# One transformer block on eight cores: the attention state laid out chunk by chunk, its mask applied after the scan, and another order of the stages on all five engines

## The chip, the cores and the metric

The program runs on the 8 cores of one Trainium2 chip. Each core has five engines with a queue of instructions of its own: TensorE (PE; its weight loads are shown apart as PEld), VectorE (DVE), ScalarE (ACT), GpSimd (POOL) and SyncE (SP, which here starts every transfer). Engines wait for one another through semaphores only. The metric is the device time of the slowest core, in microseconds (us); lower is better.

## What is computed

Sixteen batch elements, two to a core, pass through one block of width 256 with 512 tokens each:

```python
h = _layernorm(x) * (1 + ca) + sa                 # sa, ca, ga, sb, cb, gb come from c
x = x + ga * attn(h, Wq, Wk, Wv, Wg, Wgt, Wo)
h = _layernorm(x) * (1 + cb) + sb
x = x + gb * ffn(h, W_r, W_k, W_v, mu_r, mu_k)
```

The attention is a chunked gated linear one, with 16 heads of 16 columns and chunks of 64 tokens (8 chunks):

```python
bc = cumsum(g);  B = bc[..., -1:]
A = (q @ k.T) * where(tril, exp(bc_i - bc_j), 0)  # inside a chunk
kv = (k * exp(B - bc)).T @ v                      # what one chunk adds to the state
o_cross = (q * exp(bc)) @ S;  S = exp(B) * S + kv # from chunk to chunk
out = (silu(g_gate) * rmsnorm(A @ v + o_cross)) @ Wo
```

The second half is `r * (relu(xk @ W_k)**2 @ W_v)`, where `xr` and `xk` mix a token with the one before it and `r = sigmoid(xr @ W_r)`.

## The kernel before

Each core holds both of its elements (e = 0 and 1) in SBUF at once, columns on the partitions in two halves of 128, or tokens on the partitions in 4 tiles of 128. PSUM gives each element four banks. The work is cut into some 45 named stages, such as `queries(e)` or `exponents(e, u)`. There is no scheduler at run time: `stage_orders()` holds one list of (stage, element) for each engine, written out by hand, and `walk` issues the stages in that order. A name such as `("head_norm", 1), 0` is part 1 of the stage for element 0. A stage has a piece on each engine that takes part in it, and the pieces find one another through semaphores; an engine works strictly in the order of its list, so a stage that waits holds up all behind it on that engine.

The course of a core, by times of the profiled execution:

- 0 to 16 us: loads, first normalisation of both elements, and dummy matmuls (`keep_clock`) on PE.
- 16 to 44: the projections. Each is three passes over a rounded operand and its rest (`h_hi`, `h_lo`; `modulate1` on DVE makes them, `round_weights` those of the weights). DVE also makes the decays (`decay_parts`).
- 44 to 62: preparation. `key_tokens` turns the keys, ACT squares them, DVE scales them (`key_scale`, into `k_dec`), `chunk_products` forms `kv` of all chunks in PSUM, `chunk_states` runs the recurrence, `raw_gates` forms the gates.
- 62 to 95: the attention loop, 8 units u for each element (half u // 4, tile u % 4). On PE a turn is `cross(u)`, `exponents(u+1)`, `attend(u)`, `scores(u+1)`, the two elements by turns; ACT and DVE turn the scores into `probs`.
- 95 to 135: `head_norm`, `attention_out`, `add_input`, second normalisation (`norm2_stats`, `norm2`, `modulate2`), `token_shift` (half 0 on DVE, half 1 on POOL), `mix`, then `ffn_keys`, `receptance` and `ffn_out` on PE, with `relu`, `sigmoid`, `ffn_squares` and `split_operand` (a rounded copy on ACT, its rest on DVE) between them. POOL's `gated_outputs` multiplies W_o and W_v by an element's gates, and `split_weights` n = 0, 1, 2 makes rounded parts of W_r and of the two gated W_v.

The state: `chunk_products` leaves `kv` of 32x32 blocks, each of two heads, in PSUM. `chunk_states(e, 0)` on DVE copies them out in two operations, times `head_block`, the mask that keeps the two 16x16 blocks of a head with itself. `chunk_states(e, 1)` is one scan over (half, column, chunk), the chunk innermost, since the scan runs along the last axis. Its result `state` has that layout, and `cross` takes a chunk's 32 columns from it with a step of 8 numbers, 32 bytes, as weights of a 32x32 matmul:

```python
state = each("state", [P, HALVES, 32, CHUNKS])
mm(place(e, t, q, c), state[e][rows, half, :, n - 1], q_dec[e][half][rows, chunk_cols(t, c)],
   start=True, stop=False)
```

The functions that the diff touches:

## Time and profile before

| | |
|---|---|
| median of 3 runs | 135.86 us |
| lowest, highest | 135.5, 138.09 us |
| profiled execution, its own time | 137.03 us |
| its span on the slowest core (core 6) | 135.5 us |
| spans of the 8 cores | 132.9 to 135.5 us |
| busy on core 6: PE, DVE, ACT, POOL | 119.9, 89.1, 79.7, 28.6 us |
| mean granted TensorE clock of the cores | 0.92 to 0.96 of 2.4 GHz |

The span goes from the first to the last instruction of a core. The time is 1.5 us above it, for the last stores and what lies around the program. All rows come from one execution on core 6; the profile records each fp32 matmul as two, and a duration of PE is modelled, so the distance from one start to the next is the better price there. "idle before <-" names what an engine waited for.

### The profile page before, as it was taken

The page shows a single profiled execution, that of the slowest core. Times are in us where ns is not written, and L with a number is a line of the kernel's source. Part 1 is how long each engine was busy: PE and PEld are TensorE (multiplying, and loading weights), DVE is VectorE, ACT ScalarE, POOL GpSimd, SP SyncE. Part 2 cuts the span into 40 slices and gives each one's busy share as a digit, 9 for nine tenths or more (in the row PEclk, how much of TensorE's full clock was granted, in tenths as well). Part 3 has the DMA queues.
Part 4 walks back from the last instruction along what each step waited for, and adds up shares of the span by engine and source line. Part 5 has one row for each costly group of instructions (what it writes and reads, how often), then busy time and mean ns, then how long its engine had stood idle before and what let it go on. Part 6 is the DMA issues. An engine that isn't in the chain of part 4 may idle for free.

```text
span 135.5 us, 4363 instructions; the slowest of 8 cores (132.9 to 135.5 us)
## 1 busy us (share of the span) xinstructions
PE 119.9 (89%) x1589; PEld 79.3 (59%) x1591; DVE 89.1 (66%) x192; ACT 79.7 (59%) x149; POOL 28.6 (21%) x57
## 2 busy tenths in 40 slices
PE   0999499999999579899997999999999899999980
PEld 0355278889986366841554545455674644758970
DVE  5556991779488558982453574238367799899672
ACT  4737869986396878972862444974503606647600
POOL 5655500000000000330000000388940020300070
PEclk9999779999999856856999999999999999999999
DMA  1899888993966400000004700000000000000026
GB/s 16 186 277 314 239 246 265 330 359 119 338 111 100 70 10 0 7 5 0 5 19 123 195 6 5 0 5 5 5 0 0 0 2 0 0 0 0 7 77 232
DMA packets 10773, 12.46 MB, mean 92 GB/s; under 512 B 1952, under 2 KB 7680, under 8 KB 10752
## 3 DMA queue, kind: packets, MB, share of 16 engines
q1 hardware_dynamic: 10752, 12.18, 31.8%
q8 instruction: 13, 0.21, 0.6%
q14 instruction: 8, 0.07, 0.2%
HBM read 5.79 MB, written 1.05 MB: 50 GB/s over the span
## 4 chain that ended last, share of the span: by engine, by line
PE 67%; DVE 10%; issue 8%; DMA 6%; ACT 3%; SPq 2%; DVEq 1%; ACTq 0%
PE ps L830 13%; PE ps L1070 8%; PE ps L1006 7%; DMA x_buf<-in_L_attn_x 6%; PE ps L1030 4%; PE ps L1040 4%; PE ps L916 4%; PE ps L991 4%; PE ps L1081 3%; PE ps L898 3%; PE ps L882 3%; PE ps L1109 3%; PE ps L1060 2%; PE ps L974 2%; PE ps L1055 2%
## 5 line engine op out<-in xcount | busy, mean ns | idle before, releaser
L1336 DVE TENSOR_TENSOR x_buf<-ps,x_buf 128x512 f32<-128x512 f32 x16 | 11.1, 691 | 16.8 <-PE ps L1006 16.8
L742 ACT ACTIVATE x_buf<-ps,kv_scale_log 128x512 f32<-128x512 f32 x16 | 11.0, 685 | 12.8 <-PE ps L991 12.8
L816 PE MATMUL ps<-chunk_keep 128*128 128x512 bf16 x34 | 10.5, 467 | 3.5 <-DVE chunk_keep L1146 3.5
L1006 PE MATMUL ps<-q_masked,k_buf 64*64 64x256 f32 x128 | 11.1, 417 | 0.9 <-issue 0.9
L592 POOL TENSOR_TENSOR h_buf<-late,h_buf 128x512 f32<-128x512 f32 x2 | 2.6, 1307 | 40.2 <-ACT chunk_decay L731 40.2
L630 ACT ACTIVATE arg_rhs<-mask_rhs,head_bias 128x512 bf16<-128x512 bf16 x16 | 10.8, 710 | 0.0
L816 PEld LDWEIGHTS ps<-chunk_keep 128*128 128x128 bf16 x35 | 3.9, 114 | 9.1 <-issue 7.1
L1040 PE MATMUL ps<-x_buf,v_pairs 64*32 64x64 f32 x512 | 7.4, 223 | 0.0
L1040 PEld LDWEIGHTS ps<-x_buf,v_pairs 64*32 64x32 f32 x512 | 4.8, 106 | 4.3 <-issue 4.3
L573 POOL TENSOR_TENSOR w_o_gated<-w_o,gate 128x512 f32<-128x512 f32 x1 | 1.3, 1272 | 28.1 <-ACT gate L679 28.1
L1109 PE MATMUL ps<-q_masked,w_fk 128*128 128x512 f32 x16 | 7.2, 593 | 0.0
L991 PE MATMUL ps<-arg_rhs,arg_lhs 128*64 128x512 bf16 x32 | 6.7, 417 | 0.0
L761 ACT ACTIVATE rstd<-ln_mv,eps_ln 128x4 f32<-128x4 f32 x2 | 0.6, 297 | 10.3 <-DVE ln_mv L1179 10.3
L1379 DVE SCALAR_TENSOR_TENSOR q_masked<-q_masked,mu,k_buf 128x512 f32<-128x512 f32 x8 | 6.3, 825 | 0.2 <-DVE q_masked L415 0.2
L1006 PEld LDWEIGHTS ps<-q_masked,k_buf 64*64 64x64 f32 x128 | 3.6, 136 | 4.7 <-issue 3.7
L946 PE MATMUL ps<-ident,k_buf 128*128 128x128 f32 x16 | 3.9, 392 | 2.4 <-ACT k_tail L699 2.0
L415 POOL TENSOR_TENSOR q_masked<-k_buf 128x512 f32<-128x512 f32 x2 | 2.1, 1040 | 16.2 <-ACT k_buf L772 16.2
L882 PE MATMUL ps<-h_hi,w_gt 128*128 128x512 f32 x8 | 3.3, 530 | 2.2 <-DVE h_hi L1237 2.2
L916 PE MATMUL ps<-w_v,h_hi 128*128 128x256 f32 x32 | 5.1, 282 | 0.0
L838 PE MATMUL ps<-ident,x_buf 128*128 128x128 f32 x32 | 4.8, 280 | 0.4 <-DVE x_buf L1183 0.4
L1347 DVE TENSOR_TENSOR late<-late 128x512 f32<-128x512 f32 x4 | 3.5, 870 | 2.1 <-ACT late L757 2.1
L1109 PEld LDWEIGHTS ps<-q_masked,w_fk 128*128 128x128 f32 x16 | 3.0, 190 | 3.1 <-issue 2.9
(187 smaller groups left out, 306.5 us busy)
## 6 DMA issues: line engine op xcount, KB each, us to landing
q_masked<-chunk_decay SPq DMA_DIRECT2D x1, 2048.0 KB, 9.8
q_masked<-chunk_decay SPq DMA_DIRECT2D x2, 1024.0 KB, 8.7
wmod_or_x<-in_L_wmod SPq DMA_DIRECT2D x4, 256.0 KB, 7.3
q_masked<-late SPq DMA_DIRECT2D x16, 64.0 KB, 2.4
wmod_or_x<-in_L_attn_x SPq DMA_DIRECT2D x8, 128.0 KB, 2.4
out<-k_buf SPq DMA_DIRECT2D x3, 256.0 KB, 2.2
x_buf<-in_L_attn_x SPq DMA_DIRECT2D x2, 256.0 KB, 4.9
x_buf<-in_L_attn_x SPq DMA_DIRECT2D x1, 512.0 KB, 8.8
```

The source lines that it names most:

```text
L630: a.activation(arg_rhs[:, h, :].rearrange("p (n c) -> p n c", c=CHUNK), mask_rhs[:].unsqueeze(1).to_broadcast([P, CHUNKS, CHUNK]), ACT.Ide ...
L742: a.activation(probs[e][:, u % 2, :], bank(e, 2), ACT.Exp, scale=1.0 / GATE_NORM, bias=kv_scale_log[e][:, t:t + 1]).then_inc(decay_ready[e ...
L816: mm(dst, chunk_keep[:, 0:P], chunk_keep[:], start=True, stop=True)
L830: last = mm(dst, w[:, wp, k, half * P:(half + 1) * P], h_part(e, hp)[:, k, :], start=begin, stop=end)
L882: last = mm(bank(e, 2), w_gt[:, w, k].rearrange("p r h -> p (r h)"), h_part(e, h)[:, k, :], start=begin, stop=end)
L916: last = mm(bank(e, t // 2)[:, (t % 2) * D:(t % 2 + 1) * D], h_part(e, h)[:, k, t * P:(t + 1) * P], w_v[:, w, k, :], start=begin, stop=end)
L991: last = mm(bank(e, 2)[chunk_rows(c), :].rearrange("p (h n) -> p h n", h=HPH), arg_lhs[e][:, cols], arg_rhs[:, half * HPH:(half + 1) * HPH ...
L1006: last = mm(bank(e, r)[chunk_rows(c), 0:SCORE_COLS].rearrange("p (h n) -> p h n", h=GROUP), kT[e][chunk_rows(r), half, cols], q_masked[e][ ...
L1040: last = mm(place(e, t, q, c), v_pairs[e][chunk_rows(c), t, half * PAIRS + q].rearrange("p s d -> p (s d)")[:, parity * DH:parity * DH + 2 ...
L1070: last = mm(place(e, t), lhs[:, t * P:(t + 1) * P], w, start=begin, stop=end)
L1109: last = mm(bank(e, half), w_fk[:, k, half * P:(half + 1) * P], xkT[e][:, k, :], start=(k == 0), stop=(k == HALVES - 1))
L1336: v.tensor_tensor(part, scores_of(e), part, ALU.mult).then_inc(probs_ready[e], 1)
```

## The change

Three things in one edit.

1. `state` becomes (half, chunk, column). A chunk's 32 columns lie side by side, so `cross` loads its weights without a step.
2. A new stage `kv_copies(e)` on ACT copies `kv` from PSUM into `kv_new` without the mask. DVE's scan (now `chunk_states(e, 0)`) writes to `kv_run`, another half of the same buffer, and `chunk_states(e, 1)` multiplies by the mask, once for each half, while it turns the layout. The first `scores` of an element waits for the copies on ACT (they empty its banks); the first `cross` waits for half 0 of the state, and the cross of half 1 for the rest.
3. All five lists have another order.

```diff
-        state = each("state", [P, HALVES, 32, CHUNKS])
+        state = each("state", [P, HALVES, CHUNKS, 32])
+        kv_run = [late[e][:, 1, 1].rearrange("p (a e n) -> p a e n", a=HALVES, n=CHUNKS) for e in range(B)]
...
+            def kv_copies(e):
+                act.wait_ge(kv_ready[e], 1)
+                act.wait_ge(split_step[e], 3)
+                for c in range(2):
+                    a.activation(kv_new[e].rearrange("p a e (t c) -> p c a t e", c=2)[:, c],
+                                 bank(e, c)[:, 0:CHUNKS * 32].rearrange("p (a t e) -> p a t e", a=HALVES, t=TILES),
+                                 ACT.Copy).then_inc(kv_copied[e], 1)
...
             def scores(e, u):
-                    pe.wait_ge(state_step[e], 2)
+                    pe.wait_ge(kv_copied[e], 2)
...
             def cross(e, u):
                 if u == 0:
                     pe.wait_ge(qdec_ready[e], 1)
+                    pe.wait_ge(state_step[e], 2)
+                if u == TILES:
                     pe.wait_ge(state_step[e], 3)
-                if u == TILES:
...
-                        mm(place(e, t, q, c), state[e][rows, half, :, n - 1], q_dec[e][half][rows, chunk_cols(t, c)],
+                        mm(place(e, t, q, c), state[e][rows, half, n - 1, :], q_dec[e][half][rows, chunk_cols(t, c)],
...
             def chunk_states(e, step):
                 if step == 0:
-                    dve.wait_ge(kv_ready[e], 1)
-                    dve.wait_ge(head_const, 1 + PAIRS)
-                    for c in range(2):
-                        v.tensor_tensor(
-                            kv_new[e].rearrange("p a e (t c) -> p c a t e", c=2)[:, c],
-                            bank(e, c)[:, 0:CHUNKS * 32].rearrange("p (a t e) -> p a t e", a=HALVES, t=TILES),
-                            head_block[:].unsqueeze(1).unsqueeze(1).to_broadcast([P, HALVES, TILES, 32]),
-                            ALU.mult).then_inc(state_step[e], 1)
-                elif step == 1:
-                    dve.wait_ge(state_step[e], 2)
+                    dve.wait_ge(kv_copied[e], 2)
                     dve.wait_ge(decayT_step[e], 1 + HALVES)
-                    v.tensor_tensor_scan(state[e][:].rearrange("p a e n -> p (a e n)"),
+                    v.tensor_tensor_scan(kv_run[e].rearrange("p a e n -> p (a e n)"),
...
+                elif step == 1:
+                    dve.wait_ge(state_step[e], 1)
+                    dve.wait_ge(head_const, 1 + PAIRS)
+                    for half in range(HALVES):
+                        v.tensor_tensor(state[e][:, half], kv_run[e][:, half].rearrange("p e n -> p n e"),
+                                        head_block[:].unsqueeze(1).to_broadcast([P, CHUNKS, 32]),
+                                        ALU.mult).then_inc(state_step[e], 1)
```

The order moves at many places; three of them follow. Line numbers of the two programs differ by 4 to 13.

PE at the start of the projections. L838 (now L850) are the eight transposes of a normalised element, L882 (L894) its decay logits, L830 (L842) a projection; `x_buf1` and `h_hi1` belong to element 1. Before:

```order
L882 MATMUL ps<-h_lo0,w_gt 128x512 x2
L830 MATMUL ps<-h_hi0,w_q 128x512 x4
L830 MATMUL ps<-h_lo0,w_q 128x512 x2
L830 MATMUL ps<-h_hi0,w_q 128x512 x4
L830 MATMUL ps<-h_lo0,w_q 128x512 x2
L838 MATMUL ps<-ident,x_buf1 128x128 x8
L830 MATMUL ps<-h_hi0,w_k 128x512 x4
```

Now:

```order
L894 MATMUL ps<-h_lo0,w_gt 128x512 x2
L850 MATMUL ps<-ident,x_buf1 128x128 x8
L842 MATMUL ps<-h_hi0,w_q 128x512 x4
L842 MATMUL ps<-h_lo0,w_q 128x512 x2
L842 MATMUL ps<-h_hi0,w_q 128x512 x4
L842 MATMUL ps<-h_lo0,w_q 128x512 x2
L894 MATMUL ps<-h_hi1,w_gt 128x512 x4
```

The transposes of element 1 go ahead of the queries of element 0, and the decay logits of element 1 follow those queries directly; the keys of element 0 stood between.

DVE after the attention loop, from the last product with the gates on (L1347, now L1358): `add_input` (L1355, now L1366), statistics, `norm2` (L1183, now L1196), `token_shift` (L415, now L419), `mix` (L1379, now L1390), `ffn_squares` (L1393, now L1404). The number behind a name is the element. Before:

```order
L1347 TENSOR_TENSOR late0<-late0 128x512
L1342 TENSOR_TENSOR late1<-ps,late1 128x512
L1355 TENSOR_TENSOR wmod_or_x1<-ps,wmod_or_x1 128x512 x2
L1360 BN_STATS ln_stats0<-wmod_or_x1 128x6 x4
L1183 TENSOR_SCALAR x_buf0<-wmod_or_x1,ln_mv0,rstd0 128x256 x4
L1347 TENSOR_TENSOR late1<-late1 128x512
L415 TENSOR_TENSOR q_masked0<-k_buf0 128x512
L1355 TENSOR_TENSOR wmod_or_x1<-ps,wmod_or_x1 128x512 x2
L1379 SCALAR_TENSOR_TENSOR q_masked0<-q_masked0,mu,k_buf0 128x512 x2
L1360 BN_STATS ln_stats1<-wmod_or_x1 128x6 x4
L1379 SCALAR_TENSOR_TENSOR q_masked0<-q_masked0,mu,k_buf0 128x512
L1183 TENSOR_SCALAR x_buf1<-wmod_or_x1,ln_mv1,rstd1 128x256 x4
```

(Between the statistics and the normalisation stand four short aggregates, L1179, left out here.) Now:

```order
L1358 TENSOR_TENSOR late0<-late0 128x512
L1358 TENSOR_TENSOR late1<-late1 128x512
L1366 TENSOR_TENSOR wmod_or_x1<-ps,wmod_or_x1 128x512
L1371 BN_STATS ln_stats0<-wmod_or_x1 128x6 x2
L1196 TENSOR_SCALAR x_buf0<-wmod_or_x1,ln_mv0,rstd0 128x256 x4
L1371 BN_STATS ln_stats1<-wmod_or_x1 128x6 x4
L419 TENSOR_TENSOR q_masked0<-k_buf0 128x512
L1196 TENSOR_SCALAR x_buf1<-wmod_or_x1,ln_mv1,rstd1 128x256 x4
L1390 SCALAR_TENSOR_TENSOR q_masked0<-q_masked0,mu,k_buf0 128x512 x3
L419 TENSOR_TENSOR q_masked1<-k_buf1 128x512
L1390 SCALAR_TENSOR_TENSOR q_masked0<-q_masked0,mu,k_buf0 128x512
L1390 SCALAR_TENSOR_TENSOR q_masked1<-q_masked1,mu,k_buf1 128x512
```

Element 1's last product with the gates moves ahead of element 0's `add_input`, its statistics ahead of element 0's `token_shift`, and its `norm2` ahead of element 0's first `mix`. PE's list follows the same idea: both `head_norm(1)` ahead of the four `attention_out`, these in one row, then `keep_clock` 5, `modulate2` of element 0, `keep_clock` 10, `modulate2` of element 1, and only then `ffn_keys` of element 0, which stood ahead of element 1's `modulate2`.

POOL after the constants: L592 (now L596) is `query_decays`, L573 (L577) `gated_outputs`, L584 and L586 (L588, L590) a `split_weights`, L415 (L419) `token_shift`. Before:

```order
L592 TENSOR_TENSOR h_buf0<-late0,h_buf0 128x512
L592 TENSOR_TENSOR h_buf1<-late1,h_buf1 128x512
L573 TENSOR_TENSOR w_o_gated<-w_o,gate0 128x512
L584 CAST w_k<-w_fv_gated 128x512
L586 TENSOR_TENSOR w_k<-w_fv_gated,w_k 128x512
L584 CAST w_g<-w_fv 128x512
L586 TENSOR_TENSOR w_g<-w_fv,w_g 128x512
L415 TENSOR_TENSOR q_masked0<-k_buf0 128x512
L415 TENSOR_TENSOR q_masked1<-k_buf1 128x512
```

Now:

```order
L596 TENSOR_TENSOR h_buf1<-late1,h_buf1 128x512
L577 TENSOR_TENSOR w_o_gated<-w_o,gate0 128x512
L596 TENSOR_TENSOR h_buf0<-late0,h_buf0 128x512
L419 TENSOR_TENSOR q_masked0<-k_buf0 128x512
L588 CAST w_k<-w_fv_gated 128x512
L590 TENSOR_TENSOR w_k<-w_fv_gated,w_k 128x512
L419 TENSOR_TENSOR q_masked1<-k_buf1 128x512
L588 CAST w_g<-w_fv 128x512
L590 TENSOR_TENSOR w_g<-w_fv,w_g 128x512
```

Two of the three `split_weights` move from the attention loop's end to behind the two `token_shift`, and element 0's `query_decays` behind its gates. ACT issues `gate_copies`, which those gates wait for, after `exponents(3, 0)` where it stood after `exponents(5, 1)`. SP issues element 0's second load of x ahead of the later half of `query_rows`. For scale, two lines of the table:

```diff
-            1), (("chunk_states", 0), 0), ("query_decays", 0), (("chunk_states", 1), 0), (("chunk_states", 0), 1),
+            0), ("key_scale", 1), ("query_decays", 0), (("chunk_states", 0), 0), (("chunk_states", 1), 0),
```

## Rows read from the trace of the kernel before

**Rows 1.** The page: the chain of work that ended last, by engine.

```profile
PE 67%; DVE 10%; issue 8%; DMA 6%; ACT 3%; SPq 2%; DVEq 1%; ACTq 0%
```

**Rows 2.** Stretches, us: span, then busy PE, PEld, DVE, ACT, POOL, SP; clock, DMA, GB/s.

```profile
43.00:47.00 4.00, 2.20 (x26) 1.55 (x25) 2.91 (x7) 3.26 (x7) 0.00 (x0) 0.89 0.54 84
...
59.00:61.00 2.00, 2.00 (x3) 0.68 (x2) 1.48 (x4) 2.00 (x4) 0.00 (x0) 0.50 0.00 0
```

**Rows 3.** The page's group of the transposes; the chain of the projections: start, us, what.

```profile
L838 PE MATMUL ps<-ident,x_buf 128*128 128x128 f32 x32 | 4.8, 280 | 0.4 <-DVE x_buf L1183 0.4
...
18.54 2.98 PE ps L830 x12
...
25.20 1.40 PE ps L882 x6
```

**Rows 4.** The timeline there: start, us, engine, line, operation, idle before.

```profile
20.05 0.72 ACT L665 ACTIVATE late<-late,one 128x512 f32<-128x512 f32 x1
...
22.49 1.44 ACT L654 ACTIVATE h_buf<-ps,mod_cols 128x512 f32<-128x512 f32 x2
...
25.04 0.69 DVE L1239 TENSOR_TENSOR h_lo<-h_buf,h_hi 128x512 fp32r<-128x512 f32 x1
```

**Rows 5.** The timeline of the preparation.

```profile
48.98 1.41 DVE L1279 SCALAR_TENSOR_TENSOR arg_lhs<-split,lhs_scale,mask_lhs 128x512 bf16<-128x512 bf16 x2
...
58.43 3.78 PE L898 MATMUL ps<-wmod_or_x,gate 128*128 128x512 f32 x4
...
58.60 0.69 ACT L742 ACTIVATE x_buf<-ps,kv_scale_log 128x512 f32<-128x512 f32 x1 [1.20 <-PE ps L991]
```

**Rows 6.** Groups by line and form: busy us, mean ns of one, idle before.

```profile
L1040 PEld LDWEIGHTS ps<-x_buf,v_pairs 64*32 64x32 f32 x512 | 4.8, 106 | 4.3 <-issue 4.3
...
L1030 PEld LDWEIGHTS ps<-late,state 32*32 32x32 f32 x112 | 2.5, 142 | 3.4 <-issue 3.4
...
L731 ACT ACTIVATE chunk_decay<-h_buf 128x224 f32<-128x224 f32 x4 | 2.2, 590 | 0.2
```

**Rows 7.** The chain in order of time, attention loop and behind it.

```profile
72.38 0.86 issue
...
94.41 0.41 PE ps L1030 x16
...
95.51 0.94 PE ps L1060 x2
...
99.12 1.98 PE ps L1081 x8
...
122.91 7.22 PE ps L1070 x60
```

**Rows 8.** The timeline behind the loop.

```profile
104.54 1.38 DVE L1183 TENSOR_SCALAR x_buf<-wmod_or_x,ln_mv,rstd 128x256 f32<-128x256 f32 x4 [0.80 <-ACT rstd L763]
...
109.60 1.40 DVE L1379 SCALAR_TENSOR_TENSOR q_masked<-q_masked,mu,k_buf 128x512 f32<-128x512 f32 x2
...
110.81 3.60 PE L1109 MATMUL ps<-q_masked,w_fk 128*128 128x512 f32 x8
...
110.92 1.40 DVE L1360 BATCH_NORM_STATS2 ln_stats<-wmod_or_x 128x6 f32<-128x256 f32 x4
...
115.78 3.69 PE L1070 MATMUL ps<-w_r,q_masked 128*128 128x256 f32 x16 [0.25 <-DVE q_masked L1379]
```

**Rows 9.** The timeline of POOL, and of DVE beside it.

```profile
89.80 0.61 POOL L584 CAST w_q<-w_r 128x512 fp32r<-128x512 f32 x1 [0.25 <-POOL w_fv_gated L573]
...
93.25 1.28 POOL L586 TENSOR_TENSOR w_k<-w_fv_gated,w_k 128x512 fp32r<-128x512 f32 x1
...
93.73 1.35 DVE L1347 TENSOR_TENSOR late<-late 128x512 f32<-128x512 f32 x1
...
94.50 1.73 POOL L573 TENSOR_TENSOR w_o<-w_o,gate 128x512 f32<-128x512 f32 x1
...
117.22 1.04 POOL L415 TENSOR_TENSOR q_masked<-k_buf 128x512 f32<-128x512 f32 x1 [8.01 <-ACT k_buf L772]
```

More of the change, by code:

```diff
@@ L49, in stage_orders @@
         sync=[
[L50 to L51 removed]
+            ("queries", 0), ("queries", 1), (("query_rows", 0), 0), (("query_rows", 0), 1), (("attention_out", 0), 0),
+            (("query_rows", 1), 0), (("query_rows", 1), 1), (("attention_out", 0), 1), ("ffn_out", 0), ("ffn_out", 1)],
         gpsimd=[
[L53 removed]
@@ L54, in stage_orders @@
-            (("split_weights", 1), 0), ("gated_outputs", 1), (("split_weights", 2), 0), ("token_shift", 0),
-            ("token_shift", 1), ("ffn_out", 0)],
+            ("query_decays", 1), ("gated_outputs", 0), ("query_decays", 0), (("split_weights", 0), 0), ("gated_outputs",
+            1), ("token_shift", 0), (("split_weights", 1), 0), ("token_shift", 1), (("split_weights", 2), 0),
+            ("ffn_out", 0)],
         scalar=[
-            ("norm1", 0), (("arg_constants", 0), 0), (("arg_constants", 1), 0), (("arg_constants", 2), 0), ("modulate1",
@@ new lines, in stage_orders @@
+            (("value_copies", 1), 1), (("value_copies", 0), 0), (("value_copies", 1), 0), ("gates", 0), ("gates", 1),
+            ("exp_table", 0), ("key_tails", 0), ("key_tokens", 0), ("scale_logs", 0), ("key_scale", 0), ("key_tails",
+            1), ("key_tokens", 1), ("scale_logs", 1), ("key_scale", 1), ("decay_products", 0), ("kv_copies", 0),
+            (("arg_constants", 11), 0), ("decay_products", 1), ("kv_copies", 1), (("arg_constants", 12), 0),
+            (("exponents", 0), 0), ("query_eps", 1), (("exponents", 0), 1), (("arg_constants", 13), 0),
@@ L77, in stage_orders @@
+            7), 1), (("heads_out", 1), 0), (("heads_out", 1), 1), (("head_norm", 1), 0), (("head_norm", 1), 1),
+            ("norm2", 0), ("modulate2", 0), ("norm2", 1), ("modulate2", 1), (("relu", 0), 0), (("relu", 1), 0),
+            (("split_operand", 2), 0), (("split_operand", 0), 1), (("split_operand", 1), 1), (("relu", 0), 1),
+            (("split_operand", 3), 0), (("relu", 1), 1), ("sigmoid", 0), (("split_operand", 2), 1), (("split_operand",
+            3), 1), ("sigmoid", 1)],
         tensor=[
-            ("modulate1", 0), ("decay_logits", 0), ("queries", 0), ("modulate1", 1), ("keys", 0), ("decay_logits", 1),
@@ L124, in stage_orders @@
+            1)],
     )
```

103 lines of the change are left out of this document (47 added, 56 removed).

## The prediction

> **What bounds the kernel now.** I read the chain of the work that ended last first. Two thirds of it are PE's, DVE has a tenth [rows 1]: a change counts where it shortens PE's work or ends a wait of PE, and an operation on another engine counts only where PE comes to wait for it. Then I read the stretches. PE idles for nearly half of the time from 43 to 47 us; in what follows (59 to 61) it is fully busy, but at a granted clock of 0.50, which is 1.2 GHz [rows 2]. So the preparation runs at the lower level, and what an idle PE costs is seen there. Last I read, stage by stage, which wait ends last: in the projections `h_hi` and `h_lo`, in the preparation the keys and the decays from DVE and ACT, in the loop nothing but PE itself, and behind it the path from `head_norm` over the normalisation and the mixes. The sum below is made on the profiled execution, 137.03 us; the median is 135.86, so I add the difference found to the median. On this kernel a measurement can tell about 2% (2.7 us) from no change.
>
> **Start of the projections.** PE did queries(0), 2.98 us from 18.54, then the transposes of element 1, then keys(0), then decay_logits(1), 1.40, at 25.20 [rows 3]. Now the transposes come at 18.54: a quarter of their 4.8 us [rows 3] is 1.2, and since their ends are modelled I take 1.0. queries(0) follows to 22.5, and decay_logits(1), if its operands were there, would end at 23.9. Its last two of six records need `h_lo`. On ACT, decay_logits(0) ends at 20.05 + 0.72 = 20.77, and modulate1(1) stands right behind it [rows 4]. From the start of that piece, 22.49, to the end of the last `h_lo`, 25.04 + 0.69 = 25.73, the trace has 3.24 us [rows 4]. So `h_lo` of element 1 is there at 20.85 + 3.24 = 24.1, and with a third of 1.40 behind it decay_logits(1) ends at 24.5: **+0.6** (0 if ACT gets through a little earlier, +1 if the key decays or DVE's first decay parts, which now stand ahead of `h_hi`, come between).
>
> **Preparation.** Three things fall off ahead of `k_dec(0)`. DVE's `arg_lhs`, 1.41 us [rows 5], stood between the key scales and `k_dec(0)` and now stands elsewhere; the masked copy out of PSUM leaves DVE; and decay_products(1) goes behind chunk_products(0) on PE. Of this the chain on ACT (silu table, `key_tails`, `key_tokens`), which ends last now and starts 0.6 later, leaves little: chunk_products(0) starts about when it did, as the 0.6 above comes off again there, and another 0.1 with it. Start and preparation together: **−0.1** (−1.5 if ACT's chain keeps its time and DVE's 1.41 counts in full, +1).
>
> The new kv_copies are four operations on ACT. No row shows them; the strided read of L731 with 224 columns is the nearest, 590 ns [rows 6], so a pair costs 1.2 us at most, or not less than 0.6 us, if half of such a row's price is its stride. They push exponents(0, 0) on ACT from 58.60 to some 61 to 61.7. The cover is raw_gates on PE, 58.43 + 3.78 = 62.2 at 1.2 GHz [rows 5]: PE needs the exponents only behind it. Price 0, margin 0.5 to 1; without that cover up to 1.2. The gates could run at 2.4 GHz after all if PE idles less; that would be half of 3.78, −1.9, of which ACT's chain then lets 0.9 through.
>
> **Attention loop.** A full `cross`, 16 records of PE, takes 0.41 us [rows 7]. The weight loads of its 32 columns with a step of 32 bytes take 142 ns; those of `attend`, also 32 columns but without a step, 106 [rows 6]. The 112 records of one form are 7 full crosses, so the two elements have 14 in all: 12 full ones and 4 of half the length, as chunk 0 has no state to read. A record each 26 ns with loads of 142 means that some six loads are under way at once. 36 ns less for each of 16, four to six at a time, are 0.10 to 0.14; the matmuls may hide a part, and I take 0.06 for a full cross and 0.05 for a half one, where fewer loads overlap: 12 × 0.06 + 4 × 0.05 = **−0.9** (0 to 14 × 0.14 = −1.9).
>
> The rows have equal columns, 106 against 142 ns [rows 6], though the tiles differ in rows as well (64 and 32). Against the change stands the Trainium skill, TensorE: Matmul & The Clock Gate, section "LDWEIGHTS (loading the stationary operand)", by which the time of a load hangs on its columns alone; by that this term would be 0. For it stands the Trainium skill, SBUF — State Buffer, section "Door 1: The DMA port swizzle (why `[64,N]` ≈ `[32,N]`)", where SBUF has lines of 16 bytes and each access that comes to a new line pays; by that a step of 32 bytes pays at every number.
>
> In the loop PE stands once for 0.86 us with "issue" [rows 7], at a time when the loads of x for the second half run; SP now starts element 0's part of them earlier, between the two `query_rows`. I take **−0.2** (0 to −0.86). POOL's `query_decays` of element 0 moves behind a product with the gates, whose copies on ACT now come right after exponents(3, 0), two units earlier than before. By POOL's 1.3 us an operation it should still be done a microsecond ahead of cross(4, 0), the first that reads it: price 0, and 1 at most if ACT is late.
>
> **Behind the loop.** Times here count from the start of the last `cross`, 94.41 [rows 7]. Before, norm2(0) began at 104.54 and ffn_keys(0) at 110.81 [rows 8], that is at +10.1 and +16.4, and the group that holds receptance(1) and all of ffn_out at 122.91 [rows 7], +28.5. Behind this start nothing on PE changes, so it is what has to be compared.
>
> Now the second head_norm, 0.94 [rows 7], stands ahead of the attention_outs, 1.98 each [rows 7]. Before, PE stood there for some 0.4 for the gated product on DVE; this falls off, and norm2(0) comes 0.5 later, at +10.6. From norm2(0) to ffn_keys(0) it was 6.3. In this stretch DVE now also has statistics (1.40) and norm2 (1.38 [rows 8]) of element 1 ahead of the first mixes; since the same had stood between the mixes of element 0 before [rows 8], and most of it falls into waits for the transposes and for ACT, I count 0.65: ffn_keys(0) at +17.55 without anything else. Then all of element 1 is normalised already, and the wait of PE between ffn_keys(0) and receptance(0), 115.78 − 110.81 − 3.60 = 1.37 [rows 8], falls off.
>
> But two of POOL's three `split_weights`, a cast and a product of 0.61 and 1.28 us [rows 9], leave the loop and come between and behind the token_shifts of 1.04 [rows 9], beside DVE's mixes. What happens where both engines work shows at the loop's end: beside POOL's L586 (93.25 to 94.53) DVE's product L1347, 0.69 elsewhere, takes 1.35, and POOL's next, from 94.50, takes 1.73 where the one before took 1.28 [rows 9]. Each time one waits for the other, and they take turns; a meeting costs DVE 0.66. Ahead of the last mix that ffn_keys(0) needs there are two, with token_shift(0) and with the first split: +17.55 + 1.3 = +18.85. From there to receptance(1) it was 12.1; less the wait of 1.37, plus two more meetings, with token_shift(1) and the second split, 1.3: +30.85, against +28.5: **+2.35** (−0.2 without any meeting: 17.55 + 12.1 − 1.37 = 28.3; +3.4 if norm2(1) meets one as well, and another mix).
>
> Sum: −0.1 − 0.9 − 0.2 + 2.35 = +1.15 on the profiled execution, and 135.86 + 1.15 = **137.0 us**.
>
> **The rivals.**
>
> - *DVE keeps its turn.* DVE has work queued without gaps, and POOL's cast ahead of the split started 0.25 late after its product [rows 9]; POOL then gets in only where DVE waits. One meeting, with token_shift(0), stays: 18.2 + 12.1 − 1.37 = 28.9, +0.4 in place of +2.35: 135.1. Against it: in the rows above POOL held its place and DVE waited.
> - *No meeting.* POOL's pieces fall into DVE's waits for ACT and PE: −0.2 in place of +2.35, 134.5. With more of DVE's 1.41 in the preparation it would reach 133.
> - *The strided load is hidden.* Its 142 ns lie beside running matmuls, and PE starts one each 26 ns either way. The loop gains nothing: 137.9. The rule on columns in the Trainium skill's TensorE: Matmul & The Clock Gate, section "LDWEIGHTS (loading the stationary operand)", would come out at this same time.
> - *The clock falls behind the loop* (the slower side). The four attention_outs end at 1.1 + 2 × 0.94 + 4 × 1.98 = +10.9 [rows 7]; keep_clock's 15 matmuls, as an estimate at 0.23 each, half of one of a head_norm's two records, fill PE to +14.4. From there it has only eight transposes until +18.85. From 43 to 47 it stood for 1.8 of 4 us, and the clock was 0.50 behind that [rows 2]. If it falls here too, ffn_keys(0), 3.60 [rows 8], runs at half speed, +3.6, of which the waits for mixes that follow cover 1.6: +2.0, 139.0. It decides if the mixes are late by about a microsecond; against it, the shorter gap ahead of ffn_keys(0) left that at its usual 3.60.
> - *The gates run at 2.4 GHz*, as PE starts its preparation otherwise: −0.9 by the above, 136.1, and 133 to 134 with a mild tail.
>
> **How the numbers follow.** Chances: the forecast 0.30, DVE keeps its turn 0.22, no meeting 0.14, hidden loads 0.12, clock 0.15, gates 0.07. Faster by over 2% means below 133.1: most of no meeting and gates would have to join a better preparation, 0.13. Slower means above 138.6: the clock, and a part of the hidden loads with one meeting more, 0.21. Within: 0.66. The range leaves a tenth out at either end: 133.4 to 139.3, which holds the ends of the unknown costs one at a time but not all together.
>
> **What would show it.** In the changed profile: decay_logits(1) on PE ending near 24.5 behind a wait for `h_lo`; exponents(0, 0) on ACT from 61 and no wait of PE behind the gates; loads of `state` near 106 ns instead of 142, and the full crosses near 0.35; ffn_keys(0) 18.85 after the last cross, with mixes of over 1 us beside POOL's splits; receptance(1) at +30.85. If the mixes stay at 0.70 or ffn_keys(0) comes at +17.5, the tail is wrong; if the granted clock behind the loop is 0.5, the slower rival holds; if PE waits for kv_copies, the cover is wrong.

## The result and the profile after

| | before | changed |
|---|---|---|
| median of 4 runs, us | 136.2 | 139.49 |
| lowest, highest | 135.5, 138.09 | 139.14, 139.82 |
| ratio, 95% interval | | 1.026 [1.020, 1.032] |
| profiled execution, its span | 137.03, 135.5 | 139.26, 137.7 |

The forecast was 137.0 with a range to 139.3; the change is slower, and by more than the range held. Medians here and below are over all runs and ratios over the fast ones alone, since some executions of each kernel are in a slower state, and the profiled ones of c1_layout_only, d2_late_mix and h2_keys_first were among the slow.

Where it went shows when each core's execution is cut at the first matmul of a stage on PE. The table has the median of the eight cores, us, from one cut to the next, worked out from the starts in the traces:

| from, to | before | changed | difference |
|---|---|---|---|
| first decay_logits to first cross | 48.0 | 47.1 | −0.9 |
| to the last cross | 29.9 | 29.4 | −0.5 |
| to ffn_keys(0) | 16.5 | 19.5 | +3.0 |
| to receptance(0) | 5.0 | 5.1 | +0.1 |
| to ffn_keys(1) | 3.5 | 3.7 | +0.2 |
| to receptance(1) | 3.15 | 3.7 | +0.6 |
| to PE's last matmul | 9.1 | 10.3 | +1.2 |

All that is gained lies ahead of the last cross, all that is lost behind it: +4.6 there in the medians of the whole stretch (41.1 and 45.7). The stretch from the start to the first decay_logits is not in the table: it took 15.3 and 14.6 us here, but 14.4 to 15.0 in the other traces whatever the kernel, so the difference is not put down to the change. The rows of the changed kernel are of core 2, its slowest. Its page, granted clock in 40 slices and the chain by engine, against [rows 1]:

```profile
PEclk9999779999999968689999999999999959888888
...
PE 73%; DMA 6%; DVE 6%; issue 5%; ACT 4%; SPq 2%; POOL 1%; DVEq 1%; ACTq 0%; POOLq 0%
```

PE's share of the chain rose from 67 to 73%. A part of this is the clock, with which the same matmuls take longer: it falls at the end, once to 5 and then to 8 tenths. The stretches, columns as in [rows 2]:

```profile
43.00:47.00 4.00, 2.15 (x27) 1.49 (x26) 3.56 (x7) 3.00 (x6) 0.00 (x0) 1.00 0.24 41
57.60:59.60 2.00, 2.00 (x3) 0.94 (x4) 1.75 (x6) 2.00 (x5) 1.35 (x1) 0.50 0.00 0
106.00:110.00 4.00, 1.56 (x8) 0.53 (x6) 3.73 (x8) 1.92 (x4) 3.51 (x3) 1.00 0.00 0
111.00:114.00 3.00, 2.79 (x5) 1.27 (x5) 3.00 (x5) 1.45 (x2) 1.31 (x2) 0.50 0.00 0
120.00:132.00 12.00, 12.00 (x68) 9.57 (x67) 6.37 (x10) 6.30 (x10) 1.50 (x2) 0.81 0.01 2
```

The first two answer to [rows 2] and look much like them. The next two are new: from 106 to 110 PE works 1.56 of 4 us while DVE and POOL are nearly full (3.73 and 3.51), and behind that the clock is 1.2 GHz. The last is new as well: 0.81, between the two levels, with PE full. The chain in order of time says who held PE up, against [rows 7]:

```profile
91.94 0.35 PE ps L1043 x16
...
95.45 7.07 PE ps L1094 x32
...
106.28 1.63 POOL q_masked L419
...
108.59 1.81 DVE x_buf L1196 x2
...
111.21 5.15 PE ps L1122 x8
116.36 3.83 PE ps L1083 x16
120.18 4.20 PE ps L1122 x8
124.38 8.81 PE ps L1083 x66
```

POOL's token_shift and DVE's norm2 stand in it, then ffn_keys(0) with 5.15 us where it was 3.60 [rows 8]. The timeline, against [rows 8] and [rows 9] (the first line, from the projections, is for later):

```profile
22.82 0.70 PE L894 MATMUL ps<-h_hi,w_gt 128*128 128x512 f32 x2 [0.26 <-DVE h_hi L1250]
...
102.65 1.38 DVE L1196 TENSOR_SCALAR x_buf<-wmod_or_x,ln_mv,rstd 128x256 f32<-128x256 f32 x4
...
106.28 1.63 POOL L419 TENSOR_TENSOR q_masked<-k_buf 128x512 f32<-128x512 f32 x1 [24.95 <-ACT k_buf L784]
...
107.22 3.17 DVE L1196 TENSOR_SCALAR x_buf<-wmod_or_x,ln_mv,rstd 128x256 f32<-128x256 f32 x4 [0.22 <-ACT rstd L775]
107.85 0.67 POOL L588 CAST w_k<-w_fv_gated 128x512 fp32r<-128x512 f32 x1
108.20 0.41 PE L850 MATMUL ps<-ident,x_buf 128*128 128x128 f32 x2 [1.45 <-DVE x_buf L1196]
108.66 1.27 POOL L590 TENSOR_TENSOR w_k<-w_fv_gated,w_k 128x512 fp32r<-128x512 f32 x1
...
110.22 0.78 PE L850 MATMUL ps<-ident,x_buf 128*128 128x128 f32 x4 [1.00 <-DVE x_buf L1196]
110.32 2.06 DVE L1390 SCALAR_TENSOR_TENSOR q_masked<-q_masked,mu,k_buf 128x512 f32<-128x512 f32 x3
```

norm2 of element 0 takes 1.38; norm2 of element 1, which begins inside POOL's token_shift and goes on beside POOL's cast and product, takes 3.17. PE waits for it twice, 1.45 and 1.00 us, and the three mixes behind it, 0.69 each, are not slowed. The groups that answer to [rows 6], and the new copies:

```profile
L1053 PEld LDWEIGHTS ps<-x_buf,v_pairs 64*32 64x32 f32 x512 | 4.8, 106 | 4.0 <-issue 3.9
...
L743 ACT ACTIVATE late<-ps 128x256 f32<-128x256 f32 x4 | 2.2, 652 | 0.0
...
L1043 PEld LDWEIGHTS ps<-late,state 32*32 32x32 f32 x112 | 1.9, 104 | 3.4 <-issue 3.4
```

The loads of the state fell from 142 to 104 ns, a full cross from 0.404 to 0.356 us.

### The profile page after: what moved, and what is told of

It is laid out like the page before. It is cut to its first block, busy times and chain, and to the rows that moved or that the text cites. A ratio compares the mean times of both kernels' runs of the same rounds, so it can differ in the third digit from the quotient of the medians.

```text
span 137.7 us, 4375 instructions; the slowest of 8 cores (135.8 to 137.7 us)
## 1 busy us (share of the span) xinstructions
PE 120.6 (88%) x1591; PEld 79.5 (58%) x1591; DVE 91.4 (66%) x192; ACT 80.9 (59%) x153; POOL 30.4 (22%) x57
## 4 chain that ended last, share of the span: by engine, by line
PE 73%; DMA 6%; DVE 6%; issue 5%; ACT 4%; SPq 2%; POOL 1%; DVEq 1%; ACTq 0%; POOLq 0%
PE ps L842 10%; PE ps L1083 9%; PE ps L1018 7%; PE ps L1122 7%; DMA x_buf<-in_L_attn_x 6%; PE ps L1094 5%; PE ps L1053 5%; PE ps L928 4%; PE ps L1003 4%; PE ps L1043 4%; PE ps L1073 3%; PE ps L894 2%; PE ps L910 2%; PE ps L986 2%; PE ps L1068 2%
## 5 line engine op out<-in xcount | busy, mean ns | idle before, releaser
L1347 DVE TENSOR_TENSOR x_buf<-ps,x_buf 128x512 f32<-128x512 f32 x16 | 11.0, 689 | 10.8 <-PE ps L1018 8.4
L596 POOL TENSOR_TENSOR h_buf<-late,h_buf 128x512 f32<-128x512 f32 x2 | 3.0, 1476 | 41.3 <-ACT chunk_decay L735 41.3
L1122 PE MATMUL ps<-q_masked,w_fk 128*128 128x512 f32 x16 | 9.5, 750 | 0.2 <-DVE q_masked L1390 0.2
L419 POOL TENSOR_TENSOR q_masked<-k_buf 128x512 f32<-128x512 f32 x2 | 2.8, 1410 | 27.7 <-ACT k_buf L784 27.7
L850 PE MATMUL ps<-ident,x_buf 128*128 128x128 f32 x32 | 5.2, 295 | 2.7 <-DVE x_buf L1196 2.7
L1390 DVE SCALAR_TENSOR_TENSOR q_masked<-q_masked,mu,k_buf 128x512 f32<-128x512 f32 x8 | 6.7, 880 | 0.0
L1122 PEld LDWEIGHTS ps<-q_masked,w_fk 128*128 128x128 f32 x16 | 3.9, 248 | 4.6 <-issue 4.6
L850 PEld LDWEIGHTS ps<-ident,x_buf 128*128 128x128 f32 x32 | 4.0, 156 | 4.3 <-issue 3.7
L409 DVE COPY v_pairs<-ps 128x256 f32<-128x256 f32 x8 | 3.0, 419 | 4.8 <-ACT h_buf L693 4.7
L784 ACT ACTIVATE k_buf<-ps,mod_cols 128x512 f32<-128x512 f32 x4 | 2.9, 775 | 4.8 <-PE ps L850 4.8
L445 POOL TENSOR_TENSOR k_buf<-k_buf,wmod_or_x 128x512 f32<-128x512 f32 x2 | 2.5, 1292 | 13.9 <-DVE k_buf L1413 13.9
L894 PE MATMUL ps<-h_hi,w_gt 128*128 128x512 f32 x8 | 3.5, 526 | 2.4 <-DVE h_hi L1250 2.4
L762 ACT ACTIVATE late<-ps 128x512 f32<-128x512 f32 x4 | 2.4, 598 | 5.2 <-PE ps L1053 2.7
L1353 DVE TENSOR_TENSOR late<-ps,late 128x512 f32<-128x512 f32 x4 | 2.8, 691 | 3.9 <-ACT late L762 3.9
```

The lines of the kernel that those rows point to most:

```text
L850: last = nc.tensor.transpose(bank(e, first_bank + half)[:, t * P:(t + 1) * P], src[:, t, half * P:(half + 1) * P], ident[:])
L1122: last = mm(bank(e, half), w_fk[:, k, half * P:(half + 1) * P], xkT[e][:, k, :], start=(k == 0), stop=(k == HALVES - 1))
L1347: v.tensor_tensor(part, scores_of(e), part, ALU.mult).then_inc(probs_ready[e], 1)
```

## The experiments

Each kernel was timed beside the kernel before on the same chip; four chips served, A to D below, four kernels on each. Ratios are to the kernel before, with a 95% interval where the runs gave one. "Cores at 0.81" counts those whose granted clock in the trace was at that level behind ffn_keys(0).

| kernel | chip | median us | ratio | last cross to end, us | cores at 0.81 |
|---|---|---|---|---|---|
| a1_tail_before | A | 135.31 | 0.985 [0.975, 0.996] | 41.1 | 0 |
| b1_tail_after | A | 140.74 | 1.023 [1.014, 1.033] | 45.4 | 6 |
| a2_splits_early | A | 137.15 | 0.993 [0.986, 0.999] | 42.8 | 6 |
| a3_more_dummies | A | 138.56 | 1.018 [1.013, 1.023] | 44.4 | 8 |
| c1_layout_only | B | 139.23 | 1.014 [1.006, 1.023] | 41.1 | 0 |
| a5_strided | B | 136.03 | 0.993 [0.988, 0.997] | 41.0 | 2 |
| d2_late_mix | B | 138.11 | 1.008 [1.004, 1.012] | 44.7 | 6 |
| d3_outs_in_row | B | 136.35 | not given | 41.1 | 2 |
| h3_tail_before_again | C | 135.29 | 0.987 [0.982, 0.992] | 41.2 | 2 |
| h4_change_again | C | 138.93 | 1.012 [1.004, 1.019] | 43.9 | 0 |
| h1_no_gap | C | 137.06 | 1.000 [0.996, 1.005] | 41.3 | 2 |
| h2_keys_first | C | 141.37 | 1.021 [1.011, 1.032] | 46.4 | 0 |
| k1_before | D | 138.08 | two runs | 41.0 | 0 |
| k2_change | D | 137.73 | two runs | 43.7 | 0 |
| k3_old_tail | D | 134.94 | two runs | 41.0 | 0 |
| k4_splits | D | 136.35 | two runs | 41.1 | 0 |

**The order behind the loop, taken out and put in.** a1_tail_before: the changed kernel, but from `heads_out(1, 0)` on (on PE from `cross(7, 0)`) the old lists of ACT, DVE and PE, and POOL's splits ahead of the token_shifts.

```diff
 tensor:
-  attend 7,1; head_norm 1,0; head_norm 1,1; attention_out 0,0; 1,0; 0,1; 1,1; keep_clock 5; modulate2 0;
-  keep_clock 10; modulate2 1; ffn_keys 0; receptance 0
+  head_norm 1,0; attend 7,1; attention_out 0,0; 1,0; 0,1; head_norm 1,1; keep_clock 5; modulate2 0;
+  attention_out 1,1; keep_clock 10; ffn_keys 0; modulate2 1; receptance 0
 gpsimd:
-  split_weights 0; gated_outputs 1; token_shift 0; split_weights 1; token_shift 1; split_weights 2
+  split_weights 0; split_weights 1; gated_outputs 1; split_weights 2; token_shift 0; token_shift 1
```

> The changed kernel with the order of the kernel before behind the attention loop, on PE, ACT, DVE and POOL; everything ahead of it stays changed. Theory (the order behind the loop costs all of the loss, and what lies ahead is a gain): the last cross starts some 2.7 us earlier than in the kernel before, from there to the end it takes 41.1 us as there, not 45.8, the granted clock behind the loop stays at 1.0, and the time is 133.5 to 134.8. Rival (the low clock at the end, 0.81, comes from the denser front or from the layout and not from the order behind the loop): the 0.81 is still there in the last 15 us, receptance and ffn_out take 2 us more than before, and the time is 136 to 137.

b1_tail_after: the kernel before with the lists of the change behind the loop, the opposite edit.

> The kernel before, with the changed order behind the attention loop on PE, ACT, DVE and POOL and nothing else of the change. Theory (the order behind the loop costs all): from the last cross to ffn_keys(0) 19.4 us in place of 16.5, ffn_keys(0) at a granted clock of 0.5, and 4 to 5 us slower than the kernel before, 140 to 141. Rival (it costs only together with the earlier front, for instance through the clock): under 2.5 us slower, below 138.7.

Taken out, the stretch behind the last cross is back at 41.1 us, and the first part keeps its gain: 0.985, and 0.987 once more on chip C (h3_tail_before_again). The absolute time, 135.3, is half a microsecond above what was expected; its chip ran the kernel before slower too. Put in alone, it costs 4.3 us behind the last cross, 45.4. The theory holds in both directions: the order behind the loop makes nearly all of the loss by itself, 4.3 of 4.6 us, without the layout, the copies and the front's order. The timelines of the two, first the old order:

```profile
108.67 3.60 PE L1122 MATMUL ps<-q_masked,w_fk 128*128 128x512 f32 x8
...
111.46 1.38 DVE L1196 TENSOR_SCALAR x_buf<-wmod_or_x,ln_mv,rstd 128x256 f32<-128x256 f32 x4 [0.16 <-ACT rstd L775]
...
115.09 1.04 POOL L419 TENSOR_TENSOR q_masked<-k_buf 128x512 f32<-128x512 f32 x1 [8.01 <-ACT k_buf L784]
```

and then the kernel before with the new order there:

```profile
109.28 2.75 DVE L1185 TENSOR_SCALAR x_buf<-wmod_or_x,ln_mv,rstd 128x256 f32<-128x256 f32 x4
...
110.12 0.41 PE L840 MATMUL ps<-ident,x_buf 128*128 128x128 f32 x2 [1.88 <-DVE x_buf L1185]
111.53 1.30 PE L840 MATMUL ps<-ident,x_buf 128*128 128x128 f32 x6 [1.00 <-DVE x_buf L1185]
112.84 5.00 PE L1111 MATMUL ps<-q_masked,w_fk 128*128 128x512 f32 x8
```

In the old order norm2 of element 1 runs alone, 1.38; in the new one it is 2.75, PE waits, and ffn_keys(0) is long.

**POOL's splits.** a2_splits_early: the changed kernel with the `gpsimd` line of the diff above and nothing else.

> The changed kernel with POOL's order of the splits as in the kernel before: all three split_weights ahead of the two token_shifts. Theory (POOL's work beside DVE's norm2 of element 1 is what makes it 3.2 us long and leaves PE idle): norm2 of element 1 takes near 1.4 to 2.1 us, the wait of PE ahead of the last transposes of 1.0 us falls off, the one of 1.45 to 1.9 stays or shrinks, ffn_keys(0) starts 1 to 1.5 us earlier, and 1.5 to 3.5 us come off, 136 to 138. Rival (the order on DVE and PE does it, without POOL): token_shift alone keeps norm2 long, ffn_keys(0) comes at most 0.4 us earlier, the clock falls as before, and the time stays within 1 us of 139.5.

```profile
108.20 1.80 DVE L1196 TENSOR_SCALAR x_buf<-wmod_or_x,ln_mv,rstd 128x256 f32<-128x256 f32 x4 [0.22 <-ACT rstd L775]
109.18 1.38 PE L850 MATMUL ps<-ident,x_buf 128*128 128x128 f32 x8 [1.45 <-DVE x_buf L1196]
```

norm2 takes 1.80, the wait of 1.00 is gone, that of 1.45 stays, ffn_keys(0) comes 1.5 us earlier, and on five of eight cores the clock does not fall there. From ffn_keys(0) to receptance(0) it is now 3.5 us. So the two splits cost 2.9 of the 4.6 us, and 2.5 on chip D without the level of 0.81 (k2_change against k4_splits). What remains, 42.8 against 41.1, is the level of 0.81 on six cores: k4_splits, the same kernel on chip D without that level, takes 41.1 us, as long as the old order. In the median core the rest of the new order on PE, ACT and DVE is then worth nothing either way: ffn_keys(0) comes 1.5 to 1.6 later than in the kernel before, receptance(0) needs no transposes ahead of it and gets 1.5 back. In the time, which goes by the slowest core, it is a loss still: on chip D k4 took 136.35 us and the old order (k3_old_tail) 134.94, two runs each, and on chip C h1_no_gap has a ratio of 1.000 where the old order has 0.987. The profile of k4 shows how: one core of eight, core 1, is not the median one.

```profile
107.87 1.38 PE L850 MATMUL ps<-ident,x_buf 128*128 128x128 f32 x8 [1.45 <-DVE x_buf L1196]
109.50 5.37 PE L1122 MATMUL ps<-q_masked,w_fk 128*128 128x512 f32 x8 [0.25 <-DVE q_masked L1390]
```

A wait of 1.45 to 1.6 is left on all cores, and on this one the clock falls behind it: its stretch behind the last cross takes 42.7 us, and it ends last. In h1 the two slowest stretches, 43.1 and 43.3, are those of the two cores at 0.81.

**The price of the clock.** a3_more_dummies keeps the splits late and fills PE's wait.

```diff
-  keep_clock 10
+  keep_clock 18
```

> The changed kernel with 18 in place of 10 dummy matmuls ahead of element 1's modulate2 on PE, so that PE is busy for some 1.8 us more of its wait for norm2 of element 1. It tells the price of the wait from the price of the clock. Theory (the clock falls because PE idles, and this costs 1.5 us at ffn_keys(0) and 2 more at the 0.81 level that follows): the granted clock stays at 1.0, ffn_keys(0) takes 3.6 us in place of 5.15, it starts at the same time as without, and the time is 136 to 137.5. Rival (the wait alone costs, and the 0.81 level has nothing to do with the idle PE): ffn_keys(0) is shorter, but the mixes and ffn_out end where they did, 138.5 to 139.5.

```profile
105.85 4.05 PE L828 MATMUL ps<-chunk_keep 128*128 128x512 bf16 x18
...
108.64 3.18 DVE L1196 TENSOR_SCALAR x_buf<-wmod_or_x,ln_mv,rstd 128x256 f32<-128x256 f32 x4 [0.22 <-ACT rstd L775]
...
111.65 0.73 PE L850 MATMUL ps<-ident,x_buf 128*128 128x128 f32 x4 [1.00 <-DVE x_buf L1196]
112.63 3.67 PE L1122 MATMUL ps<-q_masked,w_fk 128*128 128x512 f32 x8 [0.25 <-DVE q_masked L1390]
```

The wait for norm2 is the same and ffn_keys(0) starts at the same distance, 19.5, but takes 3.67, and receptance(0) follows after 3.5 in place of 5.1: the lower clock there is worth 1.5 us, as the theory said. The level of 0.81 was on all eight cores nevertheless. That part of the theory, that it follows from the idle PE, fell: the end came 1.3 us earlier, not 3, and the time of 138.56 lies in the rival's range.

**Where 0.81 comes from.** Several kernels asked what PE does ahead of it. The first, d2_late_mix, splits early, has the last mix for receptance(0) later:

```diff
-  mix 2,0; token_shift 1; mix 3,0; mix 0,1; ffn_squares 0,0; mix 1,1
+  mix 2,0; token_shift 1; mix 0,1; mix 1,1; mix 3,0; ffn_squares 0,0
```

> The changed kernel with all splits of POOL early, and on DVE the last mix that receptance(0) needs behind the first two mixes of element 1, so that PE stands about a microsecond between ffn_keys(0) and receptance(0). It asks where the clock of 0.81 at the end comes from. Theory (PE's uninterrupted work from ffn_keys(0) on, on all cores at once, brings it): no 0.81 on most cores, ffn_out 1.2 us shorter, receptance(0) 1 us later, and in sum the same time as with the splits early alone, ratio 0.985 to 0.993. Rival (the attention_outs in a row, or something ahead of ffn_keys, bring it): 0.81 as before on six or more cores from 115 to 117 us, and the ratio is 0.995 to 1.003.

```profile
111.73 3.67 PE L1122 MATMUL ps<-q_masked,w_fk 128*128 128x512 f32 x8 [0.25 <-DVE q_masked L1390]
...
116.43 3.93 PE L1083 MATMUL ps<-w_r,q_masked 128*128 128x256 f32 x14 [1.03 <-DVE q_masked L1390]
```

The wait of 1.03 us is there, and in the execution that was profiled six cores are at 0.81 all the same: a pause there does not keep it away. The ratio, 1.008, is above what either side had expected. d3_outs_in_row takes the old order behind the loop but keeps both head_norms and the four attention_outs in a row; against a1_tail_before, on PE:

```diff
-  head_norm 1,0; attend 7,1; attention_out 0,0; 1,0; 0,1; head_norm 1,1; keep_clock 5; modulate2 0; attention_out 1,1
+  attend 7,1; head_norm 1,0; head_norm 1,1; attention_out 0,0; 1,0; 0,1; 1,1; keep_clock 5; modulate2 0
```

> The changed kernel with the old order behind the loop, except that both head_norms and the four attention_outs stay in a row as in the change (on DVE and ACT too). The second half of the question on 0.81. Theory (the row from ffn_keys(0) on brings it, not the attention_outs): no 0.81, ffn_keys(0) about 0.5 us later than with the old order, receptance(0) 0.5 us earlier against it, ratio 0.98 to 0.99. Rival (the attention_outs in a row bring it): 0.81 in the last 15 us on most cores, and the ratio is 0.995 to 1.005.

Two cores had it, so the row of attention_outs alone does not bring it to six or eight; the stretch took 41.1 us, no better than the old order. Then h1_no_gap, splits early and 18 dummies, and h2_keys_first, splits early and `ffn_keys 0` ahead of `modulate2 1` on PE, beside the change itself on the same chip:

> The changed kernel with all splits of POOL early and 18 in place of 10 dummy matmuls ahead of element 1's transposes, so that PE has no idle time of over 0.5 us behind the loop. Theory of the burst (0.81 comes when PE goes from over a microsecond of idle time into matmuls without a break): no 0.81 on at least five cores, ratio 0.975 to 0.985. Theory of the unbroken row (0.81 comes from ffn_keys and receptance without the transposes between): 0.81 on six or more cores from 115 to 117 us, the time as with the splits early alone, 0.985 to 1.0.

> The changed kernel with all splits of POOL early, and on PE ffn_keys(0) ahead of element 1's transposes, as in the order before; nothing else. Theory of the unbroken row: the transposes of 1.3 us between ffn_keys(0) and receptance(0) keep 0.81 away on at least six cores, receptance(0) starts 1.3 us later, the end comes 1.8 us earlier by the clock, ratio 0.98 to 0.99. Theory of the burst: PE's idle time ahead of ffn_keys(0) is longer still, over 2 us, the clock falls to 0.5 there on most cores, and 0.81 follows on five or more, ratio 1.0 to 1.02.

> The changed kernel unchanged, for a comparison on one chip. Both theories: ratio to the kernel before 1.02 to 1.03; a clock of 0.5 at ffn_keys(0) and of 0.81 from 117 us on, on six or more cores.

> The changed kernel with the old order behind the loop once more, on the same chip as the changed kernel itself. Theory (ahead of the last cross the change gains 1.5 to 2.5 us, behind it it loses 4.6): ratio to the kernel before 0.982 to 0.990, no clock of 0.81 on at least six cores, and 4 us less than the changed kernel. Rival (its first ratio of 0.985 was the chip): 0.995 or above.

This chip did not answer the question, since the change itself had no core at 0.81 there: both theories had expected six or more. So the level hangs on more than the order. That it is the chip, and not the single execution, is supported by the clock that every run has on record: its mean over the cores was 0.925 to 0.929 in all four runs of the first result and 0.936 to 0.944 in all four here. The chip gave two other things. Without the level the change is 1.2% slower, not 2.6%, with 43.9 us behind the last cross, and the old order behind the loop takes 3.6 us less. And h2 lost a little more than either theory said; core 4 of it:

```profile
108.71 5.37 PE L1122 MATMUL ps<-q_masked,w_fk 128*128 128x512 f32 x8 [3.08 <-DVE q_masked L1390]
...
117.43 3.69 PE L1083 MATMUL ps<-w_r,q_masked 128*128 128x256 f32 x16 [2.48 <-DVE q_masked L1390]
```

PE goes to ffn_keys(0) early and waits 3.08 us, since DVE still has norm2 of element 1 ahead of the mixes; the clock falls; and the last mix stands on DVE behind token_shift(1), which now waits for PE's late transposes: 2.48 more. PE's order and DVE's belong together.

Last, four kernels on one more chip:

> The kernel before, profiled on the chip of the next three runs. Theory (0.81 comes with what PE does behind the loop): no 0.81, as in its first profile. Rival (it comes with the chip): 0.81 in the last 20 us on as many cores as in the three that follow.

> The changed kernel. Theory: where 0.81 is seen at all on this chip, it is on more cores here than in the kernel before; with it the way from receptance(1) to PE's end takes 10.3 us, without 9.1. Rival: as many cores as in the kernel before. In either case a clock of 0.5 at ffn_keys(0) on all cores, since PE idles 2.5 us ahead of it.

> The changed kernel with the old order behind the loop. Theory: 0.81 on no core or one pair of cores, and the stretch behind the loop takes 41.1 us. Rival: as many cores as in the change.

> The changed kernel with all splits of POOL early. Theory: 0.81 on about as many cores as in the change, since PE has no transposes behind ffn_keys(0) here either; without 0.81 the stretch behind the loop takes 41.0 us, as in the kernel before. Rival: as many cores as in the kernel before.

No core had 0.81 in any of them. On this chip the change and the kernel before differ by less than their own two runs do (137.3 and 138.2 against 137.9 and 138.3), while the old order behind the loop has 134.6 and 135.3. Two stretches of the change there, columns as above:

```profile
110.50:113.50 3.00, 2.75 (x6) 1.17 (x6) 3.00 (x5) 1.45 (x2) 0.98 (x1) 0.61 0.00 0
120.00:130.00 10.00, 10.00 (x66) 8.15 (x64) 6.38 (x10) 6.26 (x10) 0.88 (x1) 1.00 0.01 2
```

The fall behind PE's wait is there on seven of eight cores, the level at the end is not. In sum: on chips A and B, and in the first result, the kernels with the new place of the transposes on PE had six to eight cores at 0.81, the others none or two; on C and D nobody had more than two. That it takes both, such a chip and such an order, fits all of these, but what in the order brings it was not found. Each count is of one execution, and counts vary: the mean clock over the cores is 0.932 in the profiled run of a3 and 0.932 to 0.951 in its nine others.

The clock records of these traces show one thing more. The level comes to pairs of cores, 0 and 1, 2 and 3, 4 and 5, 6 and 7: in each of the nine profiles that have it, both cores of a pair have it or neither has. The two of a pair also begin together, 0.2 us apart by each core's own time, as 117.5 and 117.3 us on cores 0 and 1 of the change, while the pairs there begin between 117.0 and 118.4. Whether the two cores of a pair have to do the same work at the same time was not asked.

**The layout.** a5_strided is a1 with the state's axes of before, and c1_layout_only is the kernel before with the new layout, copies and mask but the old lists. The edit of a5, against a1 (the operation with the mask loses its turn of the layout with it):

```diff
-  state [P, HALVES, CHUNKS, 32];  mm(..., state[e][rows, half, n - 1, :], ...)
+  state [P, HALVES, 32, CHUNKS];  mm(..., state[e][rows, half, :, n - 1], ...)
```

> The changed kernel with the old order behind the loop, and with the state's axes as in the kernel before (step of 32 bytes in the weights of cross); the mask still comes behind the scan, without the turn. Theory (the step alone makes the loads long): loads of 141 ns, a full cross of 0.40 us, the loop 0.7 us longer than with the old order behind the loop alone, ratio to the kernel before 0.99 to 0.993 where that had 0.985. Rival (the load's time hangs on its columns, the shorter loads came from elsewhere): loads stay at 104 ns and the time does not move.

> The kernel before with parts 1 and 2 of the change alone (state laid out chunk by chunk, kv copied by ACT, mask behind the scan) and all five lists in the old order; the copies stand behind the decay products on ACT. Theory (the layout is a gain by itself, the loss lies in the order behind the loop): a full cross takes 0.36 us in place of 0.40, the loop gets 0.7 us shorter, the copies of 0.65 us each are hidden by raw_gates; ratio to the kernel before 0.990 to 1.000. Rival (the copies on ACT hold up exponents(0, 0) in the old order and eat the gain): the first cross comes 0.7 us or more later and the ratio is 1.000 to 1.010.

With the step back, the group of the loads in a5:

```profile
L1043 PEld LDWEIGHTS ps<-late,state 32*32 32x32 f32 x112 | 2.5, 142 | 3.4 <-issue 3.4
```

142 ns and 0.405 us a cross: the step alone makes the loads and the crosses long. The whole loop was as long as a1's, though (29.9 both): what the shorter crosses give, 12 × 0.048 + 4 × 0.036 = 0.7 us, is within what PE's "issue" waits differ from run to run. The ratio of 0.993 on another chip, against 0.985 and 0.987, points the same way as the 0.7 us and does not prove it. c1 is the rival's case, and worse. Core 2 of it:

```profile
57.22 1.11 ACT L744 ACTIVATE late<-ps 128x256 f32<-128x256 f32 x2 [0.70 <-PE ps L987]
...
63.26 0.31 PE L1044 MATMUL ps<-late,state 32*32 32x64 f32 x8 [0.80 <-DVE x_buf L1348]
```

ACT's copies come ahead of its first exponents, DVE's scan and mask ahead of its first probs, and PE waits at the first cross, 0.6 to 2.4 us by core. In the old order the layout loses 1.4%; it needs the new order of the front. What that order gains without the layout no run shows, so the gain of the front is not divided between the two.

## Why the prediction was wrong, point by point

The step that failed is the term behind the loop, +2.35. It measured +4.6: +3.6 up to receptance(1), where the prediction takes its difference, and +1.0 behind it, where it has that nothing on PE changes. Where the level of 0.81 was absent the term was +2.6 to +2.8. That this comes near the forecast is chance, for three of its parts missed. (As stated they add up to +30.88, not +30.85, which changes nothing.) The three:

- *Who meets POOL.* The step said that two meetings, with token_shift(0) and the first split, would delay the mixes by 0.66 each. The mixes were not slowed (0.69). It was norm2 of element 1 that met token_shift, cast and product, 3.17 in place of 1.38, and ffn_keys(0) came at +19.5, not +18.85. The prediction had that only in the upper bound of the term: the row that it rested on, L1347 [rows 9], has two tensors in SBUF as inputs, and norm2 has one. The Trainium skill, SBUF — State Buffer, section "Who interferes with whom", says that `tensor_scalar`, too, can run in a mode that takes the pair of ports shared with GpSimd. The 3.17 against 1.38 in this trace, and 1.80 with the splits away, agree with it.
- *The wait of 1.37 falls off.* It did, and in a2, a3 and k4 receptance(0) then follows 3.5 us after ffn_keys(0). In the change it follows after 5.1 as before: the clock fell to 0.50 behind PE's waits of 1.45 and 1.00, and ffn_keys(0) took the time instead. This is the slower rival, on all eight cores of the first profile. It was given 0.15; its mechanism and place were right, what made PE idle was norm2 and not the mixes, and its price of 2.0 was 1.5. The row of [rows 2] that showed what an idle PE costs was read for the rival and not for the sum.
- *Two more meetings behind it* (+1.3) cost PE nothing: receptance(0) to ffn_keys(1) stayed at 3.45 where the clock was full.

Not in the prediction at all was the third level of the clock. From the change with it to the change without it, the stretch behind the last cross is 1.8 to 2.0 us shorter. Between cores of one execution it cost 1.1 us (h3) to 2.3 us (d2, d3), by how early it began. The Trainium skill, TensorE: Matmul & The Clock Gate, section "Seeing it yourself", has a limit on the current that takes a die under load to 13/16 of the clock. The clock records of these traces have 0.8125, the same figure; that it is this limit no run shows. It also speaks of whole dies, and in a2, a5, b1, d2, d3, h1 and h3 two cores of a die had the level and two not; there the measurement decides. With that limit the forecast would have held one more rival: a PE made denser behind the loop may run slower.

The other steps:

- *Start of the projections*, +0.6: wrong in size. decay_logits(1) waited 0.26 us and for `h_hi` on DVE, not for `h_lo`; from the first decay_logits to the last matmuls of the projections the median went from 27.7 to 27.9, +0.2.
- *Preparation*, some −0.7: −1.1 from there to the first cross. The cover over the copies held on seven of eight cores, where PE's wait ahead of the first cross was 0.26 to 0.35. Core 1 waited 1.45: its gates, which are the cover, took 1.95 us there, and 2.8 to 3.5 on the others. c1 shows what they cost without it.
- *Shorter loads*, −0.9: right in cause, 142 to 104 ns, and −0.7 in the sum of the crosses; in the length of the loop it is not shown (29.9 with the step and without). With 32 columns and 32 rows each time, the step of 32 bytes made 142 of 104. The Trainium skill, TensorE: Matmul & The Clock Gate, section "LDWEIGHTS (loading the stationary operand)", has the columns alone set a load's time; there the measurement decides.
- *The "issue" wait*, −0.2: no gain; the loop is 0.5 shorter, less than its crosses are.
- *Sum ahead of the last cross*: −1.2 forecast, −1.4 measured.

The rivals *DVE keeps its turn* and *no meeting* fell with the 3.17 us. *The strided load is hidden* fell for the cross itself, 0.404 to 0.356 us, but not for the loop, whose length did not follow. *The gates run at 2.4 GHz* happened on core 1 (1.95 us) and in part on some others; before they took 3.1 to 3.8.
